# A Trainium2 kernel of attention over heads and a routed FFN: FFN work moved ahead of the output projection on TensorE, with ScalarE's and VectorE's order after it

**Trace summary.** One profiled execution on the slowest core, in us unless ns is written; L12 is line 12 of the kernel. 1 busy time (PEld: TensorE's weight loads), 2 busy tenths in 40 slices (PEclk: granted clock), 3 DMA queues, 4 the chain that ended last, 5 costly groups with the idle time before them and its releaser, 6 DMA issues. The chain is left out here.

```text
span 899.0 us, 14823 instructions
## 1 busy us (share of the span) xinstructions
PE 802.5 (89%) x4363; PEld 581.4 (65%) x4363; DVE 772.7 (86%) x871; ACT 659.7 (73%) x2932; POOL 672.2 (75%) x349
## 2 busy tenths in 40 slices
PE   6598888778999998999899999999899998989893
PEld 3276666556667865787567765777567865775652
DVE  7999999999998999899989998899988998893100
ACT  2568876767897789878997797868887887865331
POOL 4468887998887888887888888787887888733602
PEclk9999998999999999999999997999799997999997
DMA  2300000110001101010111011110110100011200
GB/s 65 114 12 24 24 25 24 36 59 25 24 24 34 51 24 54 31 48 24 36 48 51 24 35 42 36 54 13 36 48 27 46 31 34 29 34 42 65 7 23
DMA packets 30328, 33.43 MB, mean 37 GB/s; under 512 B 4850, under 2 KB 27488, under 8 KB 30248
## 3 DMA queue, kind: packets, MB, share of 16 engines
q1 hardware_dynamic: 24874, 23.22, 8.3%
q0 software_dynamic: 4608, 8.48, 2.7%
q10 hardware_dynamic: 766, 0.79, 0.3%
HBM read 15.61 MB, written 21.10 MB: 41 GB/s over the span
## 5 line engine op out<-in xcount | busy, mean ns | idle before, releaser
L619 POOL TENSOR_TENSOR qk_prod<-q_sb,kv_sb 128x3584 f32<-128x3584 f32 (+3 forms) x64 | 489.6, 7650 | 24.2 <-ACT kv_sb L461 16.6
L491 ACT ACTIVATE expo<-logits,neg_max 128x16 f32<-128x16 f32 x1024 | 298.6, 294 | 6.7 <-DVE neg_max L705 6.4
L722 DVE TENSOR_TENSOR pv_prod<-psD,kv_sb 128x2048 f32<-128x2048 f32 x128 | 287.3, 2286 | 2.2
L336 PE MATMUL psO<-ident,pv_prod 128*128 128x128 f32 x2048 | 253.2, 284 | 36.2 <-DVE pv_prod L722 36.2
L702 DVE TENSOR_REDUCE logits<-qk_prod 128x256 f32<-128x4096 f32 x64 | 282.6, 4416 | 1.7 <-ACT expo L491 0.7
L336 PEld LDWEIGHTS psO<-ident,pv_prod 128*128 128x128 f32 x2048 | 241.0, 147 | 61.8 <-issue 52.1
L491 ACT ACTIVATION_READ_ACCUMULATOR expo<-logits,neg_max 128x1 f32 x1024 | 192.9, 188 | 0.0
L562 POOL TENSOR_TENSOR row_sb<-var,minus_half 128x2 f32<-128x2 f32 x64 | 45.6, 712 | 114.4 <-DVE var L739 114.2
L385 PE MATMUL psF<-chosenT,w_sb 128*128 128x512 f32 x256 | 126.4, 641 | 2.0 <-ACT chosenT L541 1.8
L396 PE MATMUL psF<-w_sb,hidT 128*128 128x256 f32 x512 | 119.1, 386 | 0.0
L396 PEld LDWEIGHTS psF<-w_sb,hidT 128*128 128x128 f32 x512 | 94.6, 190 | 15.4
(11 more groups left out here) (108 smaller groups left out, 857.3 us busy)
## 6 DMA issues: line engine op xcount, KB each, us to landing
xT_sb<-xT SPq DMA_DIRECT2D x64, 128.0 KB, 2.1
out<-out_sb SPq DMA_DIRECT2D x64, 128.0 KB, 2.1
chosen_x<-chosen_dram SPq DMA_DIRECT2D x32, 130.0 KB, 2.7
w_sb<-W SPq DMA_DIRECT2D x2, 1024.0 KB, 6.3
chosen_dram<-row_sb,route POOLq DMA_INDIRECT x64, 2.4
out<-plus_sb,target POOLq DMA_INDIRECT x32, 2.4
wq_sb<-Wq ACTq DMA_DIRECT2D x1, 257.0 KB, 3.3
wout_sb<-Wout ACTq DMA_DIRECT2D x1, 256.0 KB, 4.6
```

The costliest lines, as they stand in the source:

```text
L336: mm = pe.matmul(psO[:, a * P:(a + 1) * P], pv_prod[:, g * D + a * P:g * D + (a + 1) * P], ident[:], start=(g == 0 and a == 0), stop=(g == ...
L491: e = nc.scalar.activation(expo[:, u, h * H:(h + 1) * H], logits[:, u, h * H:(h + 1) * H], ACT.Exp, bias=neg_max[:, u, h:h + 1], accum_out ...
L619: pool.tensor_tensor(products(T, 0, hp), heads(q_sb[:, T % QR, 0:hp * DH], 0, hp), keys(T, 0, hp), ALU.mult).then_inc(qk_pool, 1)
L722: dve.tensor_tensor(pv_prod[:, g0 * D:g1 * D].rearrange("p (g h d) -> p g h d", g=HALF, h=H), weight[:, g0:g1, :].unsqueeze(3).broadcast_t ...
```

**Timings so far.**

- time, median of 3 runs: 905.91 us (901.23 to 907.75)
- the profiled execution's own time: 900.85 us
- its span: 899.0 us
- TensorE matmul (PE), busy: 802.5 us, 89%
- VectorE (DVE), busy: 772.7 us, 86%
- GpSimd (POOL), busy: 672.2 us, 75%
- ScalarE (ACT), busy: 659.7 us, 73%
- mean granted TensorE clock: 0.957 of full speed

**Reference program.**

```python
q = rope(heads(x @ Wq + bq))                       # 16 heads of 16
k, v = split(heads((x @ Wdown + bdown) @ Wup + bup))
k = rope(k)                                        # same angle for q and k of a row
att = softmax(einsum('bthd,btgd->bthg', q, k) / sqrt(16))
x = layernorm(x + einsum('bthg,btgd->bthd', att, v) @ Wout + bout)

scores = x @ w_router                              # per batch of 1024 rows
top_scores, top_idx = top_k(scores, 512)
h = gelu(x[top_idx] @ W1 + b1)                     # 256 -> 1024, tanh form
update = sigmoid(top_scores) * (h @ W2 + b2)       # 1024 -> 256
out = layernorm(x + scatter_add(update, top_idx))
```

**Modification.** TensorE forms the FFN's output rows right behind the projection of the new tile, ahead of the output projection, in every iteration that has some. In iterations whose number less 13 leaves 7 or 1 when divided by 8 (while new tiles come), it forms that iteration's pair of inner units there too; the other pairs stay where they were. ScalarE's order follows: the second layer norm's squares and scales and the store of tile i-5's row come before the residual row, then in the marked iterations the pair's GELU, then the first eight of the 16 exponents, then the residual row, the score row, the copy of keys and values and the squares, and then the last eight exponents. VectorE makes the variance behind the share of products and the ranks, and no longer ahead of them. The blocks left out of the diff are removed lines, which stand unchanged in the new functions or further down.

```diff
@@ -79,6 +79,10 @@
     def due_square(i):
 
         return [(b, s) for b in range(B) for s in plans[b]["rows"].get(i if b >= B - 2 else i - 1, ())]
+
+    def hidden_early(i):
+
+        return i < NT and (i - RANK) % TB in (7 % TB, 9 % TB)
 
     LASTS = max(i for p in plans for i in p["put"]) + 1
 
@@ -327,6 +331,32 @@
                     mm = pe.matmul(psW[:, 0:E], oT_sb[:, a, :], wout_sb[:, a, :], start=False, stop=(a == KD - 1))
                 mm.then_inc(attn_made, 1)
 
+            def form_hidden(i):
+                for b, f in due("hidden", i):
+                    n = b * FT + f
+                    if n == 0:
+                        pe.wait_ge(rest_loaded, 48)
+                    wait(pe, hid_ready, n - 1)
+                    if f < 2:
+                        pe.wait_ge(chosenT_copied, KD * (b + 1))
+                    for a in range(KD):
+                        mm = pe.matmul(psF[f % 2][:], w1_sb[:, a, f * P:(f + 1) * P], chosenT[:, a, :],
+                                       start=(a == 0), stop=(a == KD - 1))
+                    mm.then_inc(hid_made, 1)
+
+            def form_rows(i):
+                for b, s in due("rows", i):
+                    n = b * KS + s
+                    if n == 0:
+                        pe.wait_ge(w2_centred, FT)
+                    pe.wait_ge(hid_ready, (b + 1) * FT)
+                    wait(pe, plus_ready, n - 1)
+                    bias_rows(psF[s % 2], BF, D)
+                    for f in range(FT):
+                        mm = pe.matmul(psF[s % 2][:, 0:D], hidT[:, f, s * P:(s + 1) * P], w2_sb[:, f, :],
+                                       start=False, stop=(f == FT - 1))
+                    mm.then_inc(proc_made, 1)
+
             def sum_values(T):
                 wait(pe, oT_copied, T)
                 for g in range(H):
@@ -347,6 +377,9 @@
                 T = tile(i, 0)
                 if T is not None:
                     project(T)
+                if hidden_early(i):
+                    form_hidden(i)
+                form_rows(i)
                 T = tile(i, 4)
                 if T is not None:
                     attention_out(T)
@@ -374,28 +407,8 @@
                         mm = pe.matmul(psR[:, j:j + 1], beats[:, T % 2, j * P:(j + 1) * P], ones_col[:],
                                        start=False, stop=(n == TB - 1), skip_group_check=True)
                     mm.then_inc(summed, 1)
-                for b, f in due("hidden", i):
...
-                    mm.then_inc(proc_made, 1)
+                if not hidden_early(i):
+                    form_hidden(i)
                 T = tile(i, 3)
                 if T is not None:
                     sum_values(T)
@@ -419,6 +432,27 @@
 
             nc.scalar.activation(gate_exp[:], warm_sb[:], ACT.Exp)
             act.wait_ge(bdown_loaded, 16)
+
+            def activate_hidden(i):
+                for b, f in due("hidden", i):
+                    if b == 0 and f == 0:
+                        act.wait_ge(rest_loaded, 48)
+                    act.wait_ge(hid_made, b * FT + f + 1)
+                    wait(act, proc_made, b * KS)
+                    nc.scalar.activation(hidT[:, f, :], psF[f % 2][:], ACT.Gelu_apprx_tanh, bias=b1_sb[:, f:f + 1]
+                                         ).then_inc(hid_ready, 1)
+
+            def exponents(T, h0, h1):
+                u = T % 2
+                if h0 == 0:
+                    act.wait_ge(max_ready, T + 1)
+                    wait(act, probs_ready, T - 1)
+                for h in range(h0, h1):
+                    e = nc.scalar.activation(expo[:, u, h * H:(h + 1) * H], logits[:, u, h * H:(h + 1) * H],
+                                             ACT.Exp, bias=neg_max[:, u, h:h + 1], accum_out=row_sum[:, u, h:h + 1])
+                if h1 == H:
+                    e.then_inc(exp_ready, 1)
@@ -437,35 +471,6 @@
                     wait(act, q_shared, shares(T - QR + 1))
                     wait(act, score_ready, T - QR + 1)
                     nc.scalar.activation(q_sb[:, T % QR, :], psQ[:, 0:QE], ACT.Copy, scale=SCALE).then_inc(q_copied, 1)
-                T = tile(i, 4)
...
                 T = tile(i, 5)
                 if T is not None:
@@ -482,15 +487,42 @@
                     act.wait_ge(rstd2_ready, b * KS + s + 1)
                     nc.scalar.activation(plus_sb[:, s, :], plus_sb[:, s, :], ACT.Copy,
                                          scale=rstd2[:, s:s + 1]).then_inc(final_ready, 1)
+                if hidden_early(i):
+                    activate_hidden(i)
+                T = tile(i, 4)
+                if T is not None:
+                    if tile(i, 2) is not None:
+                        exponents(tile(i, 2), 0, HALF)
+                    act.wait_ge(attn_made, T + 1)
+                    if T >= YR:
+                        b = (T - YR) // TB
+                        act.wait_ge(scattered[b % 2], 16 * TB * (b // 2 + 1))
+
+                    nc.scalar.activation(row_sb[:, T % YR, 0:E], psW[:, 0:E], ACT.Identity,
+                                         bias=q_sb[:, T % QR, QE - 1:QE]).then_inc(resid_ready, 1)
+                T = tile(i, 5)
+                if T is not None:
+                    act.wait_ge(row_made, T + 1)
+                    if T % TB == 0:
+                        wait(act, compared, T)
+                    n = T % TB
+                    nc.scalar.activation(score_row[:, n * P:(n + 1) * P], psQ[:, 384:512], ACT.Copy
+                                         ).then_inc(row_copied, 1)
+                T = tile(i, 0)
+                if T is not None:
+                    act.wait_ge(kv_made, T + 1)
+                    wait(act, pv_ready, 2 * (T - VR + 1))
+                    nc.scalar.activation(kv_sb[:, T % VR, :], psKV[:], ACT.Copy).then_inc(kv_copied, 1)
+                T = tile(i, 4)
+                if T is not None:
+                    act.wait_ge(resid_ready, T + 1)
+                    wait(act, stats1_ready, T - 1)
+                    wait(act, squared1, T)
+                    nc.scalar.activation(square_junk[:], row_sb[:, T % YR, 0:D], ACT.Square,
+                                         accum_out=squares1[:, T % 2:T % 2 + 1]).then_inc(squared1, 1)
                 T = tile(i, 2)
                 if T is not None:
-                    u = T % 2
-                    act.wait_ge(max_ready, T + 1)
-                    wait(act, probs_ready, T - 1)
-                    for h in range(H):
-                        e = nc.scalar.activation(expo[:, u, h * H:(h + 1) * H], logits[:, u, h * H:(h + 1) * H],
-                                                 ACT.Exp, bias=neg_max[:, u, h:h + 1], accum_out=row_sum[:, u, h:h + 1])
-                    e.then_inc(exp_ready, 1)
+                    exponents(T, H - HALF if tile(i, 4) is not None else 0, H)
                 if i == 2:
 
                     act.wait_ge(router_step, 6)
@@ -518,13 +550,8 @@
                     act.wait_ge(w2_summed, 2 * f + 2)
                     nc.scalar.activation(w2_sb[:, f, :], w2_sb[:, f, :], ACT.Identity, bias=neg_w_mean[:, g:g + 1]
                                          ).then_inc(w2_centred, 1)
-                for b, f in due("hidden", i):
-                    if b == 0 and f == 0:
-                        act.wait_ge(rest_loaded, 48)
-                    act.wait_ge(hid_made, b * FT + f + 1)
-                    wait(act, proc_made, b * KS)
-                    nc.scalar.activation(hidT[:, f, :], psF[f % 2][:], ACT.Gelu_apprx_tanh, bias=b1_sb[:, f:f + 1]
-                                         ).then_inc(hid_ready, 1)
+                if not hidden_early(i):
+                    activate_hidden(i)
                 for b in due_batch("turn", i):
                     for s in range(KS):
                         act.wait_ge(chosen_loaded[b % 2][s], 16 * (b // 2 + 1))
@@ -732,13 +759,6 @@
                     dve.scalar_tensor_tensor(out=plus_sb[:, s, :], in0=psF[s % 2][:, 0:D], scalar=gate[:, s:s + 1],
                                              in1=chosen_x[:, b % 2, s, 0:D], op0=ALU.mult, op1=ALU.add
                                              ).then_inc(plus_ready, 1)
-                if A is not None:
-
-                    dve.wait_ge(squared1, A + 1)
-                    wait(dve, rstd_ready, A - 1)
-                    dve.scalar_tensor_tensor(out=var1[:, A % 2, :], in0=var_factor[:],
-                                             scalar=squares1[:, A % 2:A % 2 + 1], in1=var_offset, op0=ALU.mult,
-                                             op1=ALU.add).then_inc(stats1_ready, 1)
                 if Z is not None and pool_heads(i) < H:
                     hp = pool_heads(i)
                     n = H - hp
@@ -775,6 +795,13 @@
                     dve.scalar_tensor_tensor(out=rank_junk[:], in0=score_row[:, n * P:(n + 1) * P], scalar=own,
                                              in1=not_before, op0=ALU.is_equal, op1=ALU.mult,
```

(26 more changed lines are left out.)

**Effect.** Change in run time: -1.0%.

The changed kernel takes 895.1 us (median of 4 runs, 894.51 to 895.61), and the kernel before on the same chip 904.04 us (901.23 to 907.75): a ratio of 0.9897 with a 95% interval of 0.9866 to 0.9929. So it is about 1% faster, with half of the 18 us that were forecast. The profiled execution took 894.51 us.

The account below looks back on a forecast made before the run. VectorE was taken to set the pace between 100 and 800 us, idle for about 30 us only. The sum: 905.9 - 18 - 8 + 10 = 890, and 2 us less for the oT waits: 888 us, range 868 to 910.

Parts of the forecast that it names:

- The FFN's rows come early, and 18.1 us of waits go: VectorE, 100 to 800 us: rows right behind the projection are ready before its products end; 18.1 us go nearly whole.
- A late variance hides 8 of 10.6 us of waits for the squares: VectorE: variance behind ranks and share, 1.5 to 2 us later, covers most single waits for ScalarE's squares; 8 of 10.6 us.
- Half of the table loads go, and 31 us of ScalarE pay for the rest: ScalarE: adjacent GELU pairs halve the loads, about 31 us, paying for half of the exponents ahead of the residual row.
- The late variance delays GpSimd's chain, and with it VectorE's logits, in one iteration of each batch: 10 us: Iteration with two scatters and two puts: GpSimd's chain starts about 1.5 us later in each of 7 batches; costs 10 us.
- Fill and tail stay: Outside 100 to 800 us: waits in fill and tail were expected not to move, so the win is some 30 us at most.

**Why the prediction was right in direction and wrong in its reasons.**

The time fell from 904.0 to 895.1 us; 888 was forecast, in a range of 868 to 910. **The main cause of the net gain is TensorE's granted clock, which the prediction left out.** In the profiled execution of the kernel before, TensorE idled 2.4 us for ScalarE's copy of oT, and in three of the later batches the clock then fell from 1.00 to 0.50 for some 10 us. These batches took 102.2 to 102.4 us, and the one before them, without a fall, 98.8 us. ScalarE's new order ends this idling for oT. In the changed kernel the clock falls only for some 4 us at a time, behind idle times of 2.04 to 2.27 us for VectorE's values, and a batch takes 98.7 to 99.7 us: no less than an undisturbed batch before. With nothing but useless products put into that idle time, and every order as before, the kernel took 891.85 us, a ratio of 0.9873, which is as much as the whole change brought (0.9897). ScalarE's and VectorE's new order without any move on TensorE ends this idling too, and the waits for the rows besides: 884.19 us, 0.9772. So the change won some 12 us by the clock and some 8 us more by its order, and lost 11 us again by the inner units moved ahead. That 895.1 us lies near the forecast is in part luck: the waits for the rows and for the squares went in about the size that was priced, but for causes that the prediction did not have, and the 11 us lost were not in the sum. The Trainium skill, in "TensorE: Matmul & The Clock Gate", Part 1, says that the array runs at 1.2 GHz when it has been idle and at 2.4 GHz when busy; the traces agree on the levels, with 0.50 behind the 2.4 us in three batches and 1.00 where they were filled, though in two batches the clock stayed at 1.00 behind the same idle time.

The steps of the prediction, one by one:

- *The FFN's rows come early, and 18.1 us of waits go.* The waits went, but not for that reason. With ScalarE's and VectorE's new order and TensorE's order left as before, the kernel took 884.19 us and had no such wait; with the rows early as well, 884.09 us. With the rows early alone, on the kernel before, it took 942.87 us: VectorE then waited 47.6 us for the squares of a late residual row, some 22 us of it in or right behind stretches in which the clock had fallen. The rows were not last in TensorE's order either, as the sums of the values stood behind them. In the trace of the kernel before, the first rows of a batch stand behind ScalarE's table load, GELU and copy of oT, for which TensorE waits 1.04 us there; that these made the rows late is read from the trace and from the run with the new order, and no run moved them alone.
- *A late variance hides 8 of 10.6 us of waits for the squares.* Misread. Of these waits 9.8 us sat in the three batches with the lower clock, and filling TensorE's idle time alone brought them to 0.8 us. With no inner units moved ahead, putting the variance back ahead of the ranks made the kernel 4 us faster (880.18 against 884.09 us).
- *Half of the table loads go, and 31 us of ScalarE pay for the rest.* This is the step that failed worst. The loads went as counted, 48 to 24, 30.8 us. But without the early pairs (the pairs of inner units that the change forms ahead in two iterations of eight), and with all 48 loads, the kernel took 884.09 us instead of 895.1: the early pairs cost 11 us. They put their matmuls, their GELU and a load ahead of the residual row, and VectorE waits 11.0 us for the score row, a wait that the sum did not have. With all exponents behind the residual and score rows in one of the two iterations alone, 7 of the 11 us came back (888.22 us). Without the early pairs VectorE's only waits from 100 to 780 us are 11.7 us ahead of the logits. The rule of the Trainium skill, in "ScalarE: Activation LUTs", Rules for kernel authors, is to do all of one table set before switching to another. Here it saved ScalarE 24 loads of 1283 ns, and the kernel lost 11 us, as the early GELUs stand ahead of a row that VectorE waits for.
- *The late variance delays GpSimd's chain, and with it VectorE's logits, in one iteration of each batch: 10 us.* The size was about right, the place only in part. The waits ahead of the logits are 10.7 us in the changed kernel, and where this was traced they end with GpSimd's product. With the variance put back in every iteration of the kernel without early pairs, 8.5 us of 11.7 went; put back in the changed kernel in the one iteration that the prediction named, it brought only 2.2 us (892.93 us), and 8.5 us of these waits were left.
- *Fill and tail stay.* Nearly: VectorE's last maxima start 7.8 us earlier (791.4 after 799.2), and the end comes 6.3 us earlier in the profiled executions.

The sum of VectorE's waits from 100 to 800 us shows where the forecast gain went: 30.0 us before, 21.7 after. 28.7 were won, 18.1 for the rows and 10.6 for the squares, and 11.0 for the score row and 10.7 ahead of the logits, 21.7 together, replace them (1.3 us of waits ahead of the logits were there before). The difference, 8.3 us, is about the measured gain.

What stays open: the clock did not fall behind the same 2.4 us in the two batches before those three, and no run tells why. How often it falls in the other executions of the kernel before was not traced. Beside the kernel with the idle time filled, their times spread over 9 us (898.76 to 907.81) at mean granted clocks of 0.948 to 0.965; those of the filled one spread over 1.3 us at 0.963 to 0.978. ScalarE's order with the variance early and nothing moved on TensorE was not tried.

**What to carry to other kernels.**

Read the granted clock by stretches before a wait is priced: here 2.4 us of idle time of TensorE were followed by some 10 us at half the clock and cost 3.5 us of a batch, and a few useless products in it showed what that was worth. Busy time taken off an engine is worth something only if another engine waits for what stands behind it; ask of each block moved ahead what it is now ahead of. When a change has several parts, run each part alone: here the rows' place was worth nothing beside the new order of ScalarE and VectorE (884.09 against 884.19 us), that order held all of the gain, and the early pairs (11 us) and the late variance (4 us) took back more than half of what was there to win.

**What the runs showed of the hardware.**

TensorE's clock fell to the lower level behind an idle time of only 2.4 us, in three batches and not in two others, and came back after some 10 us of work; in the changed kernel it fell behind 2.04 to 2.27 us, and came back after some 4 us. A switch of ScalarE's tables cost little beside the load: in the changed kernel the last exponents' read ends at 448.36, the load starts at 448.38, and the GELU starts at 449.68, 1.32 us in all. The Trainium skill, in "ScalarE: Activation LUTs", What ACT_TABLE_LOAD costs, gives 1283 ns for the load, as measured here, and about 2.66 us for a switch with its drain; this trace shows half of that.
